# Inner FP4 quantisers in seven VectorE steps with a ScalarE size, values of two tiles in PSUM, and another order of items from the first attention's tail on

### Which function is being tuned?

```python
def fp4_quant_dequant(x):               # blocks of 16 along the last dim
    xb = x.reshape(shape[:-1] + (shape[-1] // 16, 16))
    scale = jnp.maximum(jnp.max(jnp.abs(xb), axis=-1, keepdims=True) / 6.0, 1e-12)
    xn = xb / scale
    idx = jnp.searchsorted([0.25, 0.75, 1.25, 1.75, 2.5, 3.5, 5.0], jnp.abs(xn))
    return ([0, .5, 1, 1.5, 2, 3, 4, 6][idx] * jnp.sign(xn) * scale).reshape(shape)
# block 0
x = x + ga * attention(layernorm(x) * (1 + ca) + sa)       # softmax, 16 heads of 8
h = layernorm(x) * (1 + cb) + sb
q = fp4_quant_dequant
hidden = silu(q(h) @ q(w_gate).T) * (q(h) @ q(w_up).T)     # 352 wide
x = x + gb * (q(hidden) @ q(w_down).T)
# block 1
def feature_map(t, K):
    f = einsum('hdf,bhld->bhlf', K, t)                      # 16 heads, 64 features
    return maximum(concat([softmax(f), softmax(-f)], -1), 1e-12)
kv = cumsum(kf[..., None, :] * v[..., None], axis=2)        # causal linear attention
o = einsum('bhlf,bhldf->bhld', qf, kv) / (einsum('bhlf,bhlf->bhl', qf, cumsum(kf, 2)) + 1e-12)
x = x + ga * (o @ Wo)
x = x + gb * moe(layernorm(x) * (1 + cb) + sb)              # top 2 of 8 experts
```

### Which lines change?

The quantiser of the hidden tiles (`quant_h`) takes seven VectorE steps where it took nine: the two that made a power of two from the value's exponent give way to one ScalarE activation (absolute value of 2^22 times the value) between steps four and five. For tiles 2 and 3 the values and the block scales are kept in PSUM (banks 3 and 4), so `attend(0)` waits for all four quantisers, and quantiser 2 for all four hidden tiles. The quantisers of the input (`quant_x`) and of the weights keep nine steps. `BIASED` falls from 5 to 2. The items of the first attention's tail, of the feed-forward, of `LATER` and of `STEP` stand in another order.

```diff
-QUANT_STEPS = 9
+QUANT_STEPS, SIZED_STEPS = 9, 7
 EARLY_QUANT, FIRST_QUANT = 4, 6
+HALF_STEP = 2.0 ** 22
...
+TAIL = {-13: ["out0_turn", "quant_w", "out0", "quant_w"],
+        -12: ["quant_w"],
+        -10: ["out0_add"],
+        -9: ["norm_f"],
+        -7: ["late", "scale_f"] + ["quant_x"] * 2 + ["gate0", "late", "quant_x"],
+        -4: ["quant_x", "late"],
+        -3: ["quant_x"],
+        -2: ["quant_x"],
+        -1: ["quant_x"],
+        2: ["quant_x"],
+        3: ["quant_x"],
+        8: ["turn_x"]}
...
-    out0 = [("out0_turn", 0), ("out0", 0), ("out0_add", 0), ("norm_f", 0), ("scale_f", 0)] + [("quant_x", n) for n in range(QUANT_STEPS)]
-    late = [("quant_w", n) for n in range(FIRST_QUANT, QUANT_STEPS)] + [("late", n) for n in range(len(LATE))] + [("gate0", 0)]
-    while done[0] < pairs:
-        second(1)
-        if late:
-            order.append(late.pop(0))
-        if done[0] > pairs // 2 + 8 and out0:
-            order.append(out0.pop(0))
-    order += late + out0
+    turn = dict(quant_w=FIRST_QUANT)
     while done[0] < pairs + 10:
         second(1)
-    return order + [("turn_x", 0)]
+        order += numbered(TAIL.get(done[0] - pairs, []), turn)
+    return order
...
+FEED = ["out0_turn", "gate_up", "out0", "gate_up", "out0_add", "hidden", "prep", "norm_f", "hidden", "prep", "prep", "prep", "quant_h", "scale_f", "prep",
+        "quant_x", "quant_h", "size_h", "prep", "quant_x", "quant_x", "quant_h", "quant_h", "quant_x", "prep", "quant_x", "quant_h", "quant_x",
+        "quant_x", "prep", "quant_h", "quant_h", "quant_x", "quant_x", "quant_h", "quant_h", "turn_h", "turn_x", "quant_h", "down_add", "size_h",
+        "down", "gate_up", "gate_up", "quant_h", "turn_a", "norm_a", "quant_h", "warm_exp", "hidden", "scale_a", "quant_h", "hidden", "quant_h"]
 def feed_forward_order():
-    items = "out0_turn gate_up out0 gate_up out0_add norm_f hidden hidden scale_f".split() + ["prep"] * len(PREP)
-    items += ["quant_h", "quant_x"] * QUANT_STEPS + ["turn_h", "turn_x"] + ["quant_h"] * 4 + "down gate_up gate_up down_add norm_a".split()
-    items += "quant_h quant_h scale_a".split() + ["quant_h"] * 3 + "turn_a warm_exp hidden hidden quant_h quant_h quant_h quant_h".split()
-    return numbered(items, dict(out0_turn=1, out0=1, out0_add=1, norm_f=1, scale_f=1, quant_x=QUANT_STEPS, turn_x=1))
...
-LATER = {0: (["turn_h", "quant_h"], ["down"], ["down_add"] + ["quant_h"] * 2),
-         1: (["quant_h", "norm_a"], [], []),
-         2: (["quant_h"] * 2 + ["ones1"], ["scale_a", "turn_h", "quant_h"], ["turn_a"] + ["quant_h"] * 2),
-         3: ([], [], ["quant_h"]),
-         4: (["quant_h"] * 2, ["quant_h", "down"], []),
-         5: (["down_add"], ["quant_h"], ["norm_a"]),
-         6: ([], [], ["turn_a", "scale_a"]),
-         8: ([], ["down"], ["turn_h"]),
-         9: (["down_add"], [], ["norm_a"]),
-         10: ([], [], ["turn_a", "scale_a"])}
...
+LATER = {0: (["turn_h"] + ["quant_h"] * 4 + ["size_h"], ["down_add"], []),
+         1: (["norm_a"], [], ["quant_h", "down"]),
+         2: ([], ["turn_a", "ones1", "quant_h", "turn_h"], ["scale_a"] + ["quant_h"] * 3),
+         3: ([], ["quant_h", "size_h", "quant_h"], ["down_add"]),
+         4: (["quant_h"] * 2 + ["down"], ["norm_a", "quant_h"], []),
+         6: ([], ["scale_a"], ["turn_a"]),
+         8: ([], ["turn_h"], ["down_add", "down"]),
+         9: ([], ["norm_a"], []),
+         10: ([], ["turn_a", "scale_a"], [])}
...
-BIASED = 5
+BIASED = 2
...
-STEP = [("f_shift", 0), ("turn_q", 4), ("features", 0), ("turn_k", 4), ("attend", 5), ("later", 2), ("f_sum", 1), ("divide", 5), ("divided", 5),
-        ("sum_kv", 5), ("scores", 4), ("f_exp", 0), ("later", 1), ("mask", 4), ("project_add", 0), ("project", 0)]
+STEP = [("turn_k", 4), ("turn_q", 4), ("f_shift", 0), ("features", 0), ("attend", 5), ("later", 1), ("f_sum", 1), ("scores", 4), ("divided", 5),
+        ("divide", 5), ("later", 2), ("mask", 4), ("f_exp", 0), ("sum_kv", 5), ("project_add", 0), ("project", 0)]
...
+        ROUND_BANKS = {2: bank[3], 3: bank[4]}
...
+            def size_h(i):
+                act.wait_ge(S["hv_ready"], i + 1)
+                nc.scalar.activation(quant_h_scratch[1], ROUND_BANKS[i][:, 0:I0] if i >= 2 else quant_h_scratch[0], ACT.Abs, scale=HALF_STEP).then_inc(S["hs_ready"], 1)
...
+            def quantize_sized(src, dst, n, nb, scratch, turn, ready, at=0):
+                qv, qc, qt = (t[0:n, 0:nb * BLK].rearrange("p (b k) -> p b k", k=BLK) for t in scratch)
+                amax_b, scale_b, inv_b = (t[0:n, at:at + nb] for t in (amax, scale, inv))
+                wide = lambda t: t.unsqueeze(2).broadcast_to([n, nb, BLK])
+                m = mark(nc.vector.tensor_reduce(amax_b, src, AX.X, ALU.max, apply_absolute_value=True))
+                yield
+                dve.wait_ge(S["dve_step"], m)
+                m = mark(nc.vector.tensor_scalar(scale_b, amax_b, 1.0 / 6.0, EPS_Q, ALU.mult, ALU.max))
+                yield
+                dve.wait_ge(S["dve_step"], m)
+                m = mark(nc.vector.reciprocal(inv_b, scale_b))
+                yield
+                dve.wait_ge(S["dve_step"], m)
+                nc.vector.scalar_tensor_tensor(qv, src, 1.0 - 2.0 ** -22, wide(inv_b), ALU.mult, ALU.mult).then_inc(S["hv_ready"], 1)
+                yield
+                dve.wait_ge(S["hs_ready"], turn + 1)
+                m = mark(nc.vector.scalar_tensor_tensor(qt, qc, 1.5 * HALF_STEP, qv, ALU.max, ALU.add))
+                yield
+                dve.wait_ge(S["dve_step"], m)
+                m = mark(nc.vector.scalar_tensor_tensor(qv, qc, 1.5 * HALF_STEP, qt, ALU.max, ALU.subtract))
+                yield
+                dve.wait_ge(S["dve_step"], m)
+                nc.vector.scalar_tensor_tensor(dst, qv, -1.0, wide(scale_b), ALU.mult, ALU.mult).then_inc(ready, 1)
+                yield
+            def quantize_psum(i):
+                b = ROUND_BANKS[i]
+                src, v, dst, size = (t.rearrange("p (b k) -> p b k", k=BLK) for t in (hh[:, i], b[:, 0:I0], hq2[:, i], quant_h_scratch[1]))
+                nb = I0 // BLK
+                amax_b, scale_b, inv_b = (b[:, o:o + nb] for o in (384, 416, 448))
+                kept = scale[:, 0:nb]
+                wide = lambda t: t.unsqueeze(2).broadcast_to([P, nb, BLK])
+                m = mark(nc.vector.tensor_reduce(amax_b, src, AX.X, ALU.max, apply_absolute_value=True))
+                yield
+                dve.wait_ge(S["dve_step"], m)
+                nc.vector.tensor_scalar(kept, amax_b, 1.0 / 6.0, EPS_Q, ALU.mult, ALU.max)
+                m = mark(nc.vector.tensor_scalar(scale_b, amax_b, 1.0 / 6.0, EPS_Q, ALU.mult, ALU.max))
+                yield
+                dve.wait_ge(S["dve_step"], m)
+                m = mark(nc.vector.reciprocal(inv_b, scale_b))
+                yield
+                dve.wait_ge(S["dve_step"], m)
+                nc.vector.scalar_tensor_tensor(v, src, 1.0 - 2.0 ** -22, wide(inv_b), ALU.mult, ALU.mult).then_inc(S["hv_ready"], 1)
+                yield
+                dve.wait_ge(S["hs_ready"], i + 1)
+                m = mark(nc.vector.scalar_tensor_tensor(v, size, 1.5 * HALF_STEP, v, ALU.max, ALU.add))
+                yield
+                dve.wait_ge(S["dve_step"], m)
+                m = mark(nc.vector.scalar_tensor_tensor(v, size, 1.5 * HALF_STEP, v, ALU.max, ALU.subtract))
+                yield
+                dve.wait_ge(S["dve_step"], m)
+                nc.vector.scalar_tensor_tensor(dst, v, -1.0, wide(kept), ALU.mult, ALU.mult).then_inc(S["hq2_ready"], 1)
                 yield
...
             def quant_h(k):
-                i = k // QUANT_STEPS
-                if k % QUANT_STEPS == 0:
-                    dve.wait_ge(S["hh_ready"], i + 1)
+                i = k // SIZED_STEPS
+                if k % SIZED_STEPS == 0:
+                    dve.wait_ge(S["hh_ready"], NT if i >= 2 else i + 1)
                     blocks = lambda t: t[:, i].rearrange("p (b k) -> p b k", k=BLK)
-                    under_way["h"] = quantize(blocks(hh), blocks(hq2), P, I0 // BLK, quant_h_scratch, S["hq2_ready"])
+                    under_way["h"] = quantize_psum(i) if i >= 2 else quantize_sized(blocks(hh), blocks(hq2), P, I0 // BLK, quant_h_scratch, i, S["hq2_ready"])
                 next(under_way["h"])
...
                 pe.wait_ge(S["am_ready"], k + 1)
                 pe.wait_ge(S["v_ready"], k // 2 + 1)
+                if k == 0:
+                    pe.wait_ge(S["hq2_ready"], NT)
```

More of the change, by code:

```diff
@@ L5 @@
 from contextlib import ExitStack
+from collections import Counter
 F32 = mybir.dt.float32
@@ L66, with numbered @@
 PREP = [("raw_turn", n) for n in range(4)] + [("raw_fold", n) for n in range(4)]
+def numbered(items, turn):
+    order = []
+    for item in items:
+        order.append((item, turn.get(item, 0)))
+        turn[item] = turn.get(item, 0) + 1
+    return order
[11 more added lines that the diff above has]
+        8: ["turn_x"]}
 def attention0_order():
@@ L147 @@
```

(20 more changed lines are left out.)

### What does the profiler show before the change?

The page is one execution under the profiler, slowest core; times in us unless marked ns, Lnnn a source line. Parts: engine busy times, 40 slices in busy tenths (PEclk is TensorE's granted clock), DMA queues, the critical chain, the costliest instruction groups (busy, mean ns, idle before and its releaser), DMA issues.

```text
span 266.2 us, 5611 instructions; the slowest of 8 cores (264.3 to 266.2 us)
## 1 busy us (share of the span) xinstructions
PE 228.7 (86%) x2103; PEld 160.4 (60%) x2103; DVE 212.1 (80%) x490; ACT 151.2 (57%) x348; POOL 103.2 (39%) x102
## 2 busy tenths in 40 slices
PE   0798998898897878538799999999997999899993
PEld 0343343333353564214677778877897888789992
DVE  7686878999998598999599899968795776486553
ACT  2426776787876655889865764555542442632220
POOL 6712444000002100397798988878882001000000
PEclk9999999999999999956799999999999999999998
DMA  5999800000000000000000000000000000000000
GB/s 127 226 241 252 275 5 1 4 1 3 3 1 0 2 2 0 1 0 0 2 0 2 1 4 2 2 0 2 2 0 2 2 4 0 0 0 23 0 2 20
DMA packets 9962, 8.11 MB, mean 30 GB/s; under 512 B 3600, under 2 KB 8784, under 8 KB 9936
## 3 DMA queue, kind: packets, MB, share of 16 engines
q1 hardware_dynamic: 9504, 7.74, 11.4%
q10 hardware_dynamic: 432, 0.02, 0.1%
HBM read 7.46 MB, written 0.26 MB: 29 GB/s over the span
## 4 chain that ended last, share of the span: by engine, by line
PE 62%; DVE 17%; ACT 12%; issue 4%; DMA 2%; SPq 1%; ACTq 0%; POOL 0%; DVEq 0%
PE bank L1059 55%; ACT left L669 4%; PE bank L1304 4%; ACT right L620 2%; DVE left L963 2%; DMA left<-in_L_attn_W_o_u 2%; DVE NM L835 1%; DVE xn L799 1%; DVE left L946 1%; PE bank L1228 1%; DVE fsum L939 1%; ACT left L673 1%; ACT NMT L608 1%; DMA right<-NMT 1%; DVE acc L1038 1%
## 5 line engine op out<-in xcount | busy, mean ns | idle before, releaser
L1059 PE MATMUL bank<-right 128*32 128x256 f32 (+3 forms) x496 | 52.8, 356 | 6.2 <-DVE NM L835 2.2
L835 DVE TENSOR_REDUCE NM<-bank 128x1 f32<-128x512 f32 x64 | 40.6, 683 | 7.0 <-PE bank L1059 7.0
L1059 PEld LDWEIGHTS bank<-right 128*32 128x32 f32 (+2 forms) x496 | 20.0, 102 | 35.5 <-DVE NM L835 10.3
L620 ACT ACTIVATE right<-bank 128x512 f32<-128x512 f32 x64 | 34.6, 593 | 8.0 <-PE bank L1059 7.7
L532 POOL TENSOR_TENSOR left<-left,frec 128x1024 f32<-128x1024 f32 x16 | 30.7, 1921 | 3.6 <-DVE frec L940 3.4
L1059 PE MATMUL bank<-right,w 128*128 128x256 f32 x128 | 30.6, 382 | 0.3 <-DVE right L1025 0.3
L714 ACT ACTIVATE right<-bank 128x256 f32<-128x256 f32 x32 | 12.2, 384 | 26.5 <-PE bank L1059 21.7
L1025 DVE TENSOR_TENSOR right<-right,bank 128x256 f32<-128x256 f32 x32 | 13.3, 420 | 15.3 <-ACT right L714 15.1
L1059 PE MATMUL bank<-left 128*128 128x128 f32 x160 | 22.5, 289 | 3.4 <-ACT left L690 2.6
L1059 PEld LDWEIGHTS bank<-right,w 128*128 128x128 f32 x128 | 23.1, 191 | 3.2 <-DVE right L1025 0.7
L963 DVE RECIPROCAL left<-left 128x128 f32<-128x128 f32 x16 | 15.1, 942 | 11.3 <-ACT left L696 11.2
(11 more groups left out here) (212 smaller groups left out, 451.6 us busy)
## 6 DMA issues: line engine op xcount, KB each, us to landing
w<-in_L_ffn_W SPq DMA_DIRECT2D x2, 1024.0 KB, 10.0
left<-in_L_attn_Wq SPq DMA_DIRECT2D x1, 512.0 KB, 5.8
left<-in_L_attn_Wk SPq DMA_DIRECT2D x1, 512.0 KB, 6.7
wv<-in_L_attn_Wv SPq DMA_DIRECT2D x1, 512.0 KB, 4.7
wo<-in_L_attn_Wo SPq DMA_DIRECT2D x8, 64.0 KB, 4.3
right<-NMT SPq DMA_DIRECT2D x32, 1.0 KB
left<-in_L_wmod SPq DMA_DIRECT2D x1, 384.0 KB, 7.4
xin<-in_L_attn_x SPq DMA_DIRECT2D x1, 256.0 KB, 3.5
```

The costliest lines, as they stand in the source:

```text
L620: nc.scalar.activation(PT[:, 2 * (q % 2):2 * (q % 2) + 2, x, :], bank[3 + p % 3][:, :].rearrange("p (c t) -> p c t", c=2), ACT.Exp, scale= ...
L835: nc.vector.tensor_reduce(NM[:, i, h:h + 1], bank[u % 3][:, :], AX.X, ALU.max, negate=True).then_inc(S["s1_red"], 1)
L1059: return nc.tensor.matmul(o, l, r, start=start, stop=stop)
```

### What were the times without the change?

| | |
|---|---|
| median of 3 runs | 268.81 us (268.32 to 269.27) |
| the profiled execution: time, span | 268.47 us, 266.2 us |
| spans of the cores; mean granted clock | 264.3 to 266.2 us; 0.971 to 0.979 |
| busy: PE, DVE, ACT, POOL | 228.7 us (86%), 212.1 (80%), 151.2 (57%), 103.2 (39%) |
| GpSimd's multiply in `f_sum` (L532), mean of one | 1921 ns |
| GpSimd's clamp in `f_sum` (L536) | 1069 ns |
| GpSimd's subtraction of one half in `f_shift` (L520) | 1043 ns |
| chain that ended last, by engine | PE 62%, DVE 17%, ACT 12%, issue 4% |

### What happened to the run time?

The edit saved 1.2% of the run time.

The changed kernel takes 266.29 us (median; the kernel before, run beside it, 268.82 us). The measured ratio is 0.9879 with a 95% interval of 0.9850 to 0.9908, which is 3.25 us of 268.82 us (2.5 to 4.0 us by the interval); the two medians as they stand differ by 2.5 us. The ratio leaves out executions in which the cores of one die ran at a much lower clock (one of seven of the changed kernel, 293.67 us). The spans of the eight cores in the profiled execution are 261.9 to 264.2 us, against 264.3 to 266.2 us.

What follows compares the result with a forecast made beforehand. VectorE and ScalarE were taken as full until TensorE's first scores, TensorE as setting the end behind. 1.7 us from quantiser steps plus fewer exponentials put those scores 3.7 us sooner, mostly lasting: 265.3 us, between 262.3 and 268.9.

Steps and rivals of the forecast that it cites:

- What bounds the kernel where the change acts: From 107.6 to 128.2 us VectorE (19.8 of 20.6) and ScalarE (18.4) are full; after that TensorE sets the end.
- The start of the first scores behind the first minimum: Attention 1's first scores, behind the feed-forward: at 124.5 us instead of 128.2 us, 3.7 us sooner.
- the cost of a unit's small exponentials: ScalarE, three units of feature maps: each loses eight small exponentials, about 3.3 us, for one of 1.06 us.
- That GpSimd would become the pace: Behind the first exponential: GpSimd replaces ScalarE as pace, needing 5.2 us a unit, a little under TensorE's 5.7.
- The five VectorE steps less in the feed-forward: Ahead of the first f_shift: 18 quantiser steps instead of 23, about 0.33 us each, saving 1.7 us.
- That ScalarE's size is hidden behind other steps: Hidden-tile quantiser: ScalarE's new size activation was claimed to be hidden behind other steps; no size of effect given.
- The values in PSUM: VectorE's quantiser steps: should be freed of stretching like the step of 2.24 us; no gain priced.
- The way to the other side: GpSimd, with 3.1 us more, becomes the pace, SBUF steps stretch, order costs a feed-forward wait: 269.8 us; slower 0.11.

### Why the prediction came out, and the term that was mis-sized

**The main cause.** TensorE's first score products of attention 1 start sooner behind the feed-forward, because ScalarE no longer does 24 small exponentials for three units of feature maps. Each unit begins with a minimum on VectorE; the stretch from the first to the sixth unit's minimum fell from 23.56 to 20.97 us (medians of eight cores), 2.6 of the 3.25 us. On cores without a second fall of TensorE's granted clock it fell by 1.7 us (22.6 to 21.0 us); the rest of the medians' difference is that fall, which some cores had before and none has now. With BIASED alone put back to 5 in the changed kernel the stretch was 23.61 us again, and the ratio to the kernel before rose from 0.9879 to 0.9973.

**But it needs the rest of the change.** With BIASED at 2 in the kernel before, and nothing else, the ratio was 0.9999: the stretch was 21.87 us, yet the timed core was no faster: a core on which the clock fell again took 176.2 us from the second residual add of attention 0 to the end, as before (176.0 to 176.4 us). With the new quantiser in the old order it was 1.0029 at BIASED 5 and 0.9920 at BIASED 2. The new order on top of both edits brought it to 0.9879; it shortened the stretch by another 0.95 us and the feed-forward, from that residual add to the first minimum, by 0.52 us (17.47 to 16.95). The intervals of 0.9920 and 0.9879 overlap, but the traces agree: 174.0 us to the end became 172.6 us on cores without a second fall. That gain needs the values of two tiles in PSUM: in the new order with them in SBUF the ratio was 1.0056, and with the nine steps in SBUF 1.0271. Neither BIASED nor the quantiser carries the gain alone; the new order with neither was not run.

**What bounds the kernel where the change acts: held.** The prediction said that ScalarE and VectorE were full between 107.6 and 128.2 us and that TensorE sets the end behind it. In the changed kernel the time from the sixth unit on is the same within 0.1 us (59.14 and 75.48 us became 59.24 and 75.46 us), so what was won ahead of it stayed.

**The start of the first scores behind the first minimum: held, in part because two small errors cancel.** The prediction let them wait for GpSimd's work on two units behind ScalarE's first exponential, and so moved them from 20.6 to 18.6 us behind the first minimum. Measured: 20.58 and 18.65 us. The first exponential ended 5.0 us behind the minimum where 4.6 had been taken, and the rest took 13.6 us where 14.0 had been. It also put the cost of a unit's small exponentials at 3.3 us; eight of them took 2.7 us, and 3.3 us is right only with the half exponential behind them (0.6 us), which goes too. That GpSimd would become the pace was right too: its four instructions a unit (1.90, 1.04, 1.04 and 1.04 us) stand back to back in the chain of waits, 5.1 us with the gaps, and ScalarE waits 13.0 us for them between 100 and 160 us.

**The five VectorE steps less in the feed-forward: mis-sized, 1.7 us forecast, 0.44 us measured.** The step took VectorE for the only limit there, since it was busy for 16.3 of 19.6 us. But the first minimum also needs ScalarE's copy of the raw features, and ahead of that copy stand the norm, the modulated tile and a table load of 1.28 us. In the kernel before, on its slowest core, this copy was ready 1.1 us before VectorE came to it. From the residual add to the first minimum:

```profile
90.24 0.42 DVE L882 TENSOR_TENSOR xb<-xin,bank 128x256 f32<-128x256 f32 x1 [2.35 <-PE bank L1059]
...
104.06 0.45 ACT L654 ACTIVATE hTa<-bank,cols 128x128 f32<-128x128 f32 x1
104.53 1.28 ACT L613 ACT_TABLE_LOAD   x1
...
105.94 0.57 ACT L660 COPY right<-bank 128x512 f32<-128x512 f32 x1
...
107.64 0.68 DVE L929 TENSOR_REDUCE fmin<-right 128x8 f32<-128x512 f32 x1
```

In the changed kernel the copy ended at 108.57 us and the minimum began at 108.60 us:

```profile
91.65 0.42 DVE L952 TENSOR_TENSOR xb<-xin,bank 128x256 f32<-128x256 f32 x1 [2.35 <-PE bank L1129]
...
106.12 0.46 ACT L662 ACTIVATE hTa<-bank,cols 128x128 f32<-128x128 f32 x1 [0.25 <-PE bank L1354]
106.59 1.28 ACT L621 ACT_TABLE_LOAD   x1
...
108.00 0.57 ACT L668 COPY right<-bank 128x512 f32<-128x512 f32 x1
...
108.60 0.69 DVE L999 TENSOR_REDUCE fmin<-right 128x8 f32<-128x512 f32 x1
```

So at most 1.1 us of the 1.7 could be had, and the ScalarE chain itself came 0.65 us later against the second residual add (its modulated tile, `hTa`, at 14.47 us instead of 13.82 us), with ScalarE's size for the quantiser and another order of VectorE's steps ahead of it; which of the two delays it isn't separated. 1.1 less 0.65 is the 0.44 us measured. That ScalarE's size is hidden behind other steps was therefore wrong: with the new quantiser in the old order ScalarE's copy stood behind that size, and VectorE waited 1.01 us for it.

**What the sum left out: the second fall of the granted clock.** In the kernel before TensorE waited 2.60 us ahead of its first scores, with little to do before. On five of the eight cores the granted clock then fell again to the lower of its two levels (1.2 of 2.4 GHz). On four of them the stretch from the first to the sixth minimum took 24.0 to 24.1 us where the three others took 22.6 to 22.7 us; on the fifth the fall lay across its end. From the second residual add to the end the five took 176.0 to 176.4 us and the three 174.6 to 174.7 us. The windows of two cores of the kernel before, first one with the fall (core 1), then one without (core 0; columns: busy us of TensorE, its weight loads, VectorE, ScalarE and GpSimd with instructions, granted clock, DMA):

```profile
128.00:132.00 4.00, 4.00 (x20) 3.60 (x20) 1.66 (x4) 3.31 (x16) 2.27 (x3) 0.65 0.02 4
```

```profile
128.00:132.00 4.00, 4.00 (x48) 3.11 (x48) 3.07 (x8) 4.00 (x18) 3.74 (x4) 1.00 0.02 4
```

The windows of a core of the changed kernel (core 0) show one fall and no second one behind it:

```profile
113.00:118.00 5.00, 0.66 (x2) 0.19 (x2) 4.33 (x12) 3.72 (x15) 4.83 (x5) 0.79 0.00 0
118.00:123.00 5.00, 4.98 (x19) 3.96 (x20) 4.43 (x10) 2.53 (x6) 4.83 (x5) 0.53 0.02 3
123.00:128.00 5.00, 4.96 (x32) 2.89 (x34) 4.90 (x12) 2.90 (x5) 4.83 (x5) 1.00 0.00 0
128.00:132.00 4.00, 3.22 (x44) 2.72 (x37) 3.19 (x5) 2.77 (x5) 3.83 (x4) 1.00 0.00 0
```

and all eight cores took 20.9 to 21.0 us for the stretch. The slowest core is timed, and in the profiled execution of the kernel before it was one with the second fall (176.0 us): the 1.4 us counted in full. That it is gone makes up for the 1.3 us that the feed-forward didn't give. So the total (3.5 us forecast, 3.25 us measured) came out by luck: on cores without a second fall the change is worth 2.0 us (174.6 to 172.6 us), and the forecast had no term for the clock.

**The values in PSUM: right in kind, named last and worth most.** The prediction mentioned them in one sentence without a price. Put back into SBUF they cost 4.8 us, of which 2.4 us show on cores without a second fall of the clock (175.0 against 172.6 us); the rest comes with that fall, which five of eight cores then had. VectorE's steps with their large operands in SBUF took up to 2.1 us instead of 0.5 us beside GpSimd, and with BIASED at 2 GpSimd is nearly always at work. The section "SBUF: two separate sides" of the Trainium skill's page "SBUF — State Buffer" says that VectorE and GpSimd share a pair of ports by an exclusive lock held for a whole instruction, on VectorE's side for instructions with two SBUF inputs or in a two-port mode. The trace agrees in kind: a step that began 0.15 us after a GpSimd multiply of 1.90 us took 1.95 us instead of 0.34 us, and none of the quantiser's steps with an operand in PSUM took more than 0.53 us.

**The way to the other side** (GpSimd as the pace, and the SBUF steps stretched beside it, 269.8 us) didn't happen in the changed kernel, but it is what the kernel with the values in SBUF does: 24.95 us for the stretch of 20.97, and a kernel 0.56% slower than before.

**Open.** With BIASED alone the median core of ten executions gained 1.3 us and the slowest nothing. In the one that was traced the slowest core started this part 2.6 to 4.2 us behind the others and had the second fall; that the slowest cores of the other nine had it too isn't shown. Why the clock falls again on some cores and not on others isn't known either. Nor was it tried which item of the new order brings its share; that of the first attention's tail shows none, as the earliest core reached the second residual add at 89.26 us before and 89.30 us after.

### What carries over to other kernels?

Where two engines are full in the same stretch, price both before you credit either: here neither the fewer exponentials (0.9999) nor the cheaper quantiser (1.0029) made the kernel faster alone, and together with an order that fits them they gave 1.2%. Ahead of a saving on a busy engine look up when the other operand of the next step is ready; that slack caps the saving. When work moves to GpSimd, look through VectorE's steps beside it for operands that are all in SBUF, and keep one in PSUM (reductions needed no such care here). Where the slowest of several cores is timed, compare cores of the same clock first, then count how many have the fall.

### What did the runs show of the hardware?

- A VectorE step on operands in SBUF of 352 columns took 0.28 to 0.53 us in a gap of GpSimd's work and up to 2.24 us when it began beside a GpSimd instruction; even one on 22 columns took 1.33 us instead of 0.18 us. Reductions of 512 columns in SBUF took 0.65 to 0.69 us in either case, and steps of 352 columns with one large operand in PSUM 0.46 to 0.53 us.
- The delay works both ways: in the kernel with nine steps GpSimd's multiply took 1.90 us as a rule and 2.28 us at 120.16 us, where VectorE's step at 120.17 us took its usual 0.52 us; a subtraction took 1.32 us instead of 1.04 us.
- An absolute value on ScalarE between the sigmoid-linear and the exponential functions brought no table load of its own: between 60 and 130 us the timeline has loads at 90.41 and 106.59 us only, of 1.28 us each; the kernel before has two as well, at 89.00 and 104.53 us.
- The granted clock fell a second time on five of eight cores of one execution and not on the three others, with the same instructions, and the five took 1.4 to 1.8 us longer.
